# A convolution stage's ring copy, its chain of weights and three sets of DMA issues moved to other engines

## What was changed

Four things are moved, and no arithmetic is changed.

1. The copy of ring 0 (`b_ring(0, ...)`) goes from DVE to ACT. In a step ACT now does: hi of ring 1, copy of ring 0 for chunk t+1, copy of ring 1, hi of ring 2, copy of ring 2.
2. The chain of the next sample's weights moves: `group_mean` behind convolution 1 of step 27, `moments` behind convolution 0 of step 28, `hidden` behind convolution 0 of step 29, `logits` behind convolution 2 of step 29. On DVE `take_dev` stands behind lo of ring 2 in step 27 and `take_moments` behind lo of ring 1 in step 28. On POOL `norms_of` follows the block of chunk 30, not that of chunk 29.
3. The stores of the modes are issued by SP, half 0 of a sample behind load 4 of the next, half 1 behind load 7.
4. The loads of the first mode weights are issued by SP among the loads of sample 1: `load_weights` behind load 1, `load_opposite` behind load 4.

```diff
@@ convolutions, PE
-                step(n0, 27, ((group_mean, k1), None, (moments, k1)))
-                step(n0, 28, (None, None, (hidden, k1)))
-                step(n0, 29, (None, (logits, k1), None))
+                step(n0, 27, (None, (group_mean, k1), None))
+                step(n0, 28, ((moments, k1), None, None))
+                step(n0, 29, ((hidden, k1), None, (logits, k1)))
@@ convolutions, ACT
             def step(n0, t, edges=False):
-                m, down = (k % NCH for k in (t, t - 1))
+                m, up, down = (k % NCH for k in (t, t + 1, t - 1))
                 hi(1, m, m if edges else None, n0 + t)
+                b_ring(0, up % SLOTS, n0 + (t + 1))
                 b_ring(1, m % SLOTS, n0 + t)
...
             softmax_exp(0)
+            b_ring(0, 0, 0)
@@ convolutions, DVE
-            def b_ring(n, slot, count):
-                dve.wait_ge(lo_ready[n], count + 1 + 1)
-                dve.wait_ge(conv_done[n], count - 2 + CREDIT)
-                copy_b(nc.vector.tensor_copy, n, slot).then_inc(b_ready[n], 1)
...
                 lo(1, m, m if edges else None, n0 + t)
-                if extra is not None and t != NCH:
+                if extra is not None and t not in (27, NCH):
                     extra[0](*extra[1:])
-                b_ring(0, up % SLOTS, n0 + (t + 1))
                 if t:
                     lo(2, down, down if edges else None, n0 + (t - 1))
-                if extra is not None and t == NCH:
+                if extra is not None and t in (27, NCH):
                     extra[0](*extra[1:])
...
-                    extra = {27: (take_dev, k1, nb), 29: (take_hidden, k1, nb), 30: (take_coeff, k1, nb),
+                    extra = {27: (take_dev, k1, nb), 28: (take_moments, k1, nb), 29: (take_hidden, k1, nb), 30: (take_coeff, k1, nb),
...
-                    if t == 27:
-                        take_moments(k1, nb)
@@ convolutions, POOL
-                    if t == 29:
+                    if t == 30:
                         norms_of(s1, pb)
@@ forward, SP
+            def store(half, s, last_n):
+                sp.wait_ge(f_ready, last_n + 3)
+                for m in range(2):
+                    sp.dma_start(fv[s, :, m, 4 * half:4 * half + 4, :], fs[half][:, m]).then_inc(f_out[half], 16)
+            def sample(s, before, n):
                 for g in range(8):
-                    sp.wait_ge(lo_ready, n + (2 * (8 + g - NX) + 2))
+                    sp.wait_ge(lo_ready, 2 * n + (2 * (8 + g - NX) + 2))
                     load(s, g)
+                    if isinstance(s, int):
+                        some_weights(g)
+                    if g == 4:
+                        store(0, before, n + 3)
+                    if g == 7:
+                        store(1, before, n + 7)
+            def some_weights(g):
+                if g == 1:
+                    load_weights(sp, w, 0, wt, w_here)
+                if g == 4:
+                    load_opposite(sp, w, 0, wr, w_here)
@@ forward, ACT
-                    if g in (4, 8):
-                        store(g // 4 - 1, n0 + (g - 1), s)
...
-            load_weights(act, w, 0, wt, w_here)
-            load_opposite(act, w, 0, wr, w_here)
```

More of the change, by code:

```diff
@@ L599, in step @@
             def step(n0, t, x1_args=None, edges=False, extra=None):
-                m, up, down = (k % NCH for k in (t, t + 1, t - 1))
+                m, down = (k % NCH for k in (t, t - 1))
                 lo(1, m, m if edges else None, n0 + t)
-                if extra is not None and t != NCH:
+                if extra is not None and t not in (27, NCH):
                     extra[0](*extra[1:])
-                b_ring(0, up % SLOTS, n0 + (t + 1))
                 if t:
                     lo(2, down, down if edges else None, n0 + (t - 1))
-                if extra is not None and t == NCH:
+                if extra is not None and t in (27, NCH):
                     extra[0](*extra[1:])
@@ L618, in _ @@
             take_coeff(0, nb0)
-            b_ring(0, 0, 0)
             install(0, 0, 1)
@@ L915, in _ @@
                 load(0, g)
-            with sp.Fori(0, S - 1) as before:
-                s = sp.snap(before + 1)
-                n = sp.snap(before * 16)
+            def store(half, s, last_n):
[3 more added lines that the diff above has]
+            def sample(s, before, n):
                 for g in range(8):
-                    sp.wait_ge(lo_ready, n + (2 * (8 + g - NX) + 2))
+                    sp.wait_ge(lo_ready, 2 * n + (2 * (8 + g - NX) + 2))
                     load(s, g)
+                    if isinstance(s, int):
[9 more added lines that the diff above has]
+                    load_opposite(sp, w, 0, wr, w_here)
+            sample(1, 0, 0)
+            with sp.Fori(0, S - 2) as k:
+                before = sp.snap(k + 1)
+                sample(sp.snap(k + 2), before, sp.snap(before * 8))
+            store(0, S - 1, (S - 1) * 8 + 3)
+            store(1, S - 1, (S - 1) * 8 + 7)
             for b in range(NX):
@@ L1128, in take_f @@
                 nc.scalar.activation(fs[half][:, 1, k, M:P], made[:, 1, M:0:-1], ACT.Copy, scale=rs(1)).then_inc(f_ready, 1)
[L1130 to L1133, removed]
             def sample(s, even, last):
```

## What the kernel has to compute

```python
# layer 0: per-sample weights, mixed of 4 experts by the sample's channel means
gap = xn.mean(axis=(2, 3)); h = relu(gap @ w_c1.T)
coeff = softmax((h @ w_c2.T).reshape(B, 32, 4) / 30, axis=2)
w1, w2, w3 = (einsum('boe,eoc->boc', coeff, flat(w)) for w in experts)
x = x + conv(conv(conv(xn, w1), w2), w3)       # 3x3, pad 1, per sample; xn = groupnorm(x)
# layer 1: Hartley transform, the middle 64 x 64 modes mixed over channels, and back
X = dht2d(groupnorm(x)); Xr = flip(X)
t = einsum('bixy,ioxy->boxy', (X + Xr) / 2, W) + einsum('bixy,ioxy->boxy', (X - Xr) / 2, flip(W))
out = x + dht2d(pad(t), inverse=True) + bias
```

## Where the time went without the edit

| | us |
|---|---|
| median of three runs | 4815.48 (4814.95 to 4819.85) |
| the profiled execution | 4815.04 |
| its span | 4813.2 |
| PE, DVE, ACT, POOL busy | 4398.2, 3683.3, 2549.5, 1726.5 |

### Its profile

The page is one execution under the profiler, slowest core; times in us unless marked ns, Lnnn a source line. Parts: engine busy times, 40 slices in busy tenths (PEclk is TensorE's granted clock), DMA queues, the critical chain, the costliest instruction groups (busy, mean ns, idle before and its releaser), DMA issues. The chain is left out here.

```text
span 4813.2 us, 126429 instructions
## 1 busy us (share of the span) xinstructions
PE 4398.2 (91%) x43186; PEld 2826.4 (59%) x43186; DVE 3683.3 (77%) x5717; ACT 2549.5 (53%) x4890; POOL 1726.5 (36%) x1963
## 2 busy tenths in 40 slices
PE   5999999999999999999999999995887677799998
PEld 2555555555555555555555545454777677688887
DVE  5877877878778787787877877777888799565555
ACT  2666666566566665666666656565787300233333
POOL 4455454554545545455454554544000000000000
PEclk9999999999999999999999999998999788899999
DMA  5867668676686766867767777679999798899999
GB/s 143 198 153 176 168 158 191 147 181 168 151 191 155 183 166 144 191 158 181 170 149 181 171 166 170 146 182 261 330 338 328 186 198 159 326 406 404 406 406 378
DMA packets 730995, 1042.38 MB, mean 217 GB/s; under 512 B 149184, under 2 KB 612832, under 8 KB 680928
## 3 DMA queue, kind: packets, MB, share of 16 engines
q1 hardware_dynamic: 658064, 1011.11, 75.8%
q10 hardware_dynamic: 72784, 29.63, 2.4%
HBM read 746.67 MB, written 293.88 MB: 216 GB/s over the span
## 5 line engine op out<-in xcount | busy, mean ns | idle before, releaser
L350 PE MATMUL bank<-ring_B,w_now 128*64 128x512 f16 (+1 forms) x14283 | 3091.0, 377 | 90.9 <-DVE ring_B L292 60.2
L350 PE MATMUL bank<-ring_A,w_now 128*64 128x512 f16 (+1 forms) x14283 | 3091.2, 377 | 0.0
L350 PEld LDWEIGHTS bank<-ring_B,w_now 128*64 128x64 f16 x14283 | 1547.5, 109 | 1517.7 <-issue 73.0
L350 PEld LDWEIGHTS bank<-ring_A,w_now 128*64 128x64 f16 x14283 | 1547.4, 109 | 0.0
L288 ACT COPY ring_B<-ring_A 64x516 f32<-64x516 f32 x1059 | 657.7, 621 | 944.3 <-DVE ring_A L574 906.0
L574 DVE SCALAR_TENSOR_TENSOR ring_A<-bank,ring_A 128x512 f16<-128x512 f32 (+1 forms) x1027 | 700.5, 682 | 463.8 <-ACT ring_A L418 444.1
L418 ACT ACTIVATE ring_A<-bank 128x512 f16<-128x512 f32 (+1 forms) x1027 | 603.0, 587 | 275.3 <-PE bank L350 273.0
L728 POOL TENSOR_TENSOR ring_A<-xn,ring_A 128x512 f16<-128x512 f32 x515 | 584.7, 1135 | 94.6 <-POOL xn L726 92.7
L1427 DVE SCALAR_TENSOR_TENSOR i_ot<-i_ob,i_bias_bc,i_xt 128x512 f32<-128x512 f32 x512 | 363.8, 747 | 294.8 <-DMA i_xt<-x 184.5
L1371 PE MATMUL i_ob<-i_back,i_u 128*128 128x256 f32 x2048 | 529.2, 381 | 10.8 <-DVE i_ot L1427 9.3
L290 ACT COPY ring_B<-ring_A 64x516 f32<-64x516 f32 x705 | 438.3, 622 | 8.1
(11 more groups left out here) (161 smaller groups left out, 5148.8 us busy)
## 6 DMA issues: line engine op xcount, KB each, us to landing
f_xt<-x SPq DMA_DIRECT2D x128, 1024.0 KB, 6.0
i_xt<-x SPq DMA_DIRECT2D x128, 1024.0 KB, 16.2
out<-i_ot SPq DMA_DIRECT2D x128, 1024.0 KB, 14.2
st_in_A<-in_x SPq DMA_DIRECT2D x65, 1024.0 KB, 7.4
st_in_B<-in_x SPq DMA_DIRECT2D x65, 1024.0 KB, 7.8
x_in_A<-in_x SPq DMA_DIRECT2D x324, 192.0 KB, 4.0
res_A<-in_x SPq DMA_DIRECT2D x324, 192.0 KB, 5.2
res_B<-in_x SPq DMA_DIRECT2D x324, 192.0 KB, 5.0
```

The lines of the kernel that those rows point to most:

```text
L350: last = nc.tensor.matmul(dst[64 * half:64 * half + 64, 0:nb * IMG], w_now[n][:, w, 64 * dx:64 * dx + 64], r[side][:, kind, s0:s0 + nb, dx ...
```

## Timing with the edit

The edit saved 1.1% of the run time.

| | before | after |
|---|---|---|
| median (4 runs each) | 4817.4 us (4814.95 to 4819.85) | 4763.5 us (4761.96 to 4774.1) |
| ratio, 95% interval | | 0.9891 (0.9877 to 0.9906) |
| the profiled execution's span | 4813.2 us | 4762.6 us |

The change makes the kernel 1.1% faster. The forecast was 4767 us, in a range of 4738 to 4806.

A forecast was written before the change was run, and what follows sets the result against it. PE was taken to be full in mid-sample, with gain only at sample ends, and DVE and DMA near full in the forward stage. Convolutions 32, stores 20, weights -4: 48 us off 4815.04 gives 4767 us, range 4738 to 4806.

The forecast's parts named there:

- POOL's chain: Sample's end: three weight mixings among four blocks are late next; 29.7 us, ending at 684.9, gaining 1.8 us a sample.
- ScalarE's cycle: Mid-sample convolutions: ACT's step with the new copy takes 5.32, or 5.42 us with a wrap, against PE's 5.85.
- ACT becomes the bound: Rival, convolutions: ACT's cycle exceeds 5.85 us; at 6.05, 96 us are lost and the time is 4863; chance 0.09.
- ScalarE's late start: Step 3 of a sample: ACT enters some 1.6 us late, delaying ring 2's copies; 0.5 us a sample taken off.
- the new wait: Step 29: PE waits 1.3 us at hidden for POOL's norms_of; hidden then costs 2.0 us, where it cost 0.4.
- group_mean's wait: Step 27: group_mean waited 0.71 us for mv; moved behind convolution 1, it saves 0.75.
- Irregular periods: Convolutions: periods above 198.42 us add 18 us in all; the forecast gives back 10 of them.
- the 196.9: Convolutions: the forecast period of the sample statistics, near 196.9 us and even.
- prologue and end: Start and end of the convolutions: a gain of 2 us.
- The warning that part may not come: Forward stage: DMA share rises from 0.94 to 0.99, so the stores' 20 us gain has bounds 8 and 20.
- The gain at the start: Start of the forward stage: no weight loads issued there, a gain of 4 us.
- the loss in the queue: Forward stage: 4.2 MB of weights in SP's queue between loads cost 8 us, bounds 3 and 12.6.

The follow-up runs named there:

- chain_only: The kernel before with part 2 alone (the chain of the next weights moved); 4797.56 us, ratio 0.9973 to the kernel before.
- hidden_later: The changed kernel with hidden's matmul behind convolution 1 of step 29, not convolution 0; 4748.41 us, ratio 0.9874 to the kernel before.
- install_act: The changed kernel with the copy installing convolution 1's next weights on ScalarE in step 32, not VectorE; 4766.76 us, ratio 0.9919 to the kernel before.
- stores_only: The kernel before with part 3 alone (mode stores issued by SP); 4792.34 us, ratio 0.9966 to the kernel before.
- all_three: The changed kernel with install on ScalarE, hidden one convolution later, forward weights issued behind the first four loads; 4734.31 us, again 4728.82 (0.9853, 0.9816 to before).

## Review

### Why the prediction was right

**Bound and middle.** That all gain lies in a sample's last and first steps held: 131.00 of 131.00 us busy in the middle, before and after.

**Part 1.** Right in result and in what is late next: POOL's chain took 29.55 us (29.7 forecast), starting 2.1 after convolution 0 of step 30. Wrong in two sizes. ScalarE's cycle was 5.77, not 5.42: the working took 1.16 us for each pair of copies, a spacing seen ahead of an ACTIVATE, where the copy overlaps with what follows by 0.1. Behind a copy the next one comes after 1.28, as the rows above show (1002.43 to 1003.71, 1006.30 to 1007.58), the wrapped pair ahead of hi2 takes 1.25, and hi1 takes 0.62, not 0.50. These terms give 0.62 + 1.28 + 1.25 + 1.34 + 1.28 = 5.77. The rival "ACT becomes the bound" was thus 0.08 us away and not 0.4; it was nearer than the prediction has it. Its price, 48 us for each 0.1 us above 5.85, was about right: 6.09, 0.24 above, cost 103.
The other size is the 0.5 us a sample taken off for ScalarE's late start. It was not spent at ring 2's copies (1.3 us for ring B in all).

**Part 2.** Place and kind of the new wait were right, the size was not: hidden was costed at a wait of 1.3 us, 1.6 more than before with release and weight load. Named in the trace are 0.95 us a sample in the full change (14.3 over 15), 0.69 in chain_only (10.4 over 15), and group_mean's wait of 0.81 (12.1 over 15) is gone, as forecast (0.75). So the two moves balance or gain a little, where the steps of the prediction give a loss of 0.7 taken alone (653.05 against 652.35), and chain_only's expectation was a loss of that size. hidden_later shows that what was left of the wait is a cost of its own.

**Not foreseen.** The wait for w_now, 2.4 us a sample. Taking the install away gave next to nothing, as install_act shows: half of the stop is there without it, and most of the rest comes back at the end of POOL's chain. The prediction named the wait next in line (POOL's chain) and not the one that stands ahead of it; for the time the first is enough.

**Irregular periods and prologue.** The periods lost 33.1 us, where 20 were forecast for the regular ones and 10 for the irregular (its words, 18 less 10, would give 8 and a sum of 30; its 32 takes 10). What the prediction could only guess, that a lower clock makes periods long, the trace of before shows: each of its periods of 200 us and more holds one or two stretches of 3.4 us at half clock, and a pair of periods alike but for that is 198.42 and 200.17. The range of the periods, 198.4 to 202.5 before, is 196.8 to 198.1 after, nearly as even as forecast and 0.5 above the 196.9. The first sample statistics came 2.7 us later (288.9), where 2 us of gain were counted for prologue and end. Over the kernels with the same prologue they come at 286.9 to 288.9, so some of that is scatter. Together that is 30.4 against 32.

**Part 3.** 20 us forecast, 20.0 measured alone. The warning that part may not come, as the DMA share goes to 0.99, shows in the changed kernel: share 0.98, loads in 8.5 us. In stores_only the share is 0.99, and the gain came all the same.

**Part 4.** The gain at the start was 5.7 (4 forecast), the loss in the queue 12.8 (8 forecast), net 7 and not 4. The mis-sized term is the transfer. The prediction had 4.2 MB at 333 GB/s, 12.6 us, less what the buffers hide; the weights came at 210 to 239 GB/s and held the engines for some 20 us, of which some 7 were hidden. So the loss came out at the upper bound of 12.6 by luck: the transfer was longer than thought, and more of it was hidden. Of the two rules of the Trainium skill that the prediction weighed, both of the page "DMA: Bandwidth & Descriptors", the one of "Queues, rings and completion order", that one ring's descriptors are taken in order, fits the loads, which land in the order of their issue; by the prediction's reading of the one of "Rules for kernel authors" the loss would have been 3, which the trace doesn't show. The remark that POOL's turning of the weights costs in sample 1 what it did in sample 0 held: 3.34 us a pair in both.

**Sum.** 30.4 + 5.7 + 7.2 = 43.3 us are in the stages that were changed, where 48 were forecast; 7.3 more are in stages that were not, and bring the total to 50.6. The forecast of 4767 is within 4 us of the median, and part of that closeness is luck: two terms of part 4 and the cover were off, the periods better than thought, and the untouched stages ran fast in this trace.

### What to carry to other kernels

When work is moved to an engine in a loop that another engine bounds, add up the loop's cycle from the spacing of starts in the order that the new sequence will have, not from the best spacing seen elsewhere; here 0.1 us an instruction pair took four fifths of a cover. Ask of each removed wait which chain ends last behind it, and start that chain earlier: one matmul moved by one convolution gave 1.0 to 1.2 us a sample, taking the copy away from a stop of 2.4 us gave 0.1 to 0.3. Price a transfer by the rate that loads of its own kind reach, not by the mean of the stage: here 210 to 239 GB/s and not 333. And compare stages sample by sample: one long sample in the kernel before made up 2 us of two differences.

### What the runs showed of the hardware

A short stop of PE can cost twice. The first fence has two windows of the kernel before behind a stop of 2.42 us for ring B, in a period of 200.17 us and in one of 198.42; the second has the window of the changed kernel behind its stop of 2.36 us and the same stretch of install_act, where the stop is 1.19 us:

```profile
869.80:873.30 3.50, 3.50 (x30) 2.28 (x28) 1.75 (x5) 1.60 (x5) 2.67 (x5) 0.51 0.61 127
671.50:675.00 3.50, 3.50 (x44) 2.30 (x42) 2.15 (x5) 2.38 (x6) 2.67 (x4) 1.00 0.74 165
```

```profile
679.00:683.00 4.00, 4.00 (x34) 2.37 (x32) 1.60 (x4) 2.35 (x5) 2.23 (x5) 0.62 1.18 230
...
679.00:683.00 4.00, 3.88 (x38) 1.88 (x34) 2.60 (x6) 3.08 (x7) 2.42 (x5) 1.00 1.12 276
```

In the first row the granted clock is 0.51, that is 1.2 GHz and not 2.4, and PE starts 30 matmuls in 3.5 us, not 44. Such a stretch lasts 3.4 us, and it doesn't come behind each stop. Over the fifteen periods there are 8 of them in before, and 11 in the changed kernel, each beginning at most 1.3 us behind a stop of 2.3 to 2.4 us. In hidden_later, with the same stop, there are 6. In install_act, where that stop is 1.19 us, there is none, and in the two traces of all_three none of this kind. What a stretch costs depends on what bounds the kernel there: in before a period with one is 1.7 us longer (200.17 against 198.42); in the changed kernel, where POOL's chain sets the sample, the eleven periods with one are 0.3 us longer in the mean than the four without.

The second is the price of VectorE beside POOL: an install of 0.24 us takes 1.76, and a pair of f_xl 3.34 instead of 2.48, while the same install takes 0.51 on ScalarE in the same step.
